# Projections dealt out between the first score cells of a two-layer attention kernel

## The edit

Only phi(0), phi(1) and theta(0) stand before the loop; the other 21 projections are spread over steps 0 to 12. phi and g now go through the two banks of `psO`, theta and the turned g through `psM`. g is transposed one piece per step in steps 13 to 20, where two per step were in 8 to 11. The waits for "all of phi" and "all of x_l" become waits for the chunks that are needed. GpSimd holds x_l(5) to x_l(7) back until the weights are folded. x_h and x_l lie alternately, chunk by chunk. The second run of idling matmuls (`keep_clock`) has 8 calls, where it had 20.

```diff
-    TURN_AT = 8
+    TURN_AT = 13
+    BEFORE = (("phi", 0), ("phi", 1), ("theta", 0))
+    BETWEEN = ((("phi", 2), ("phi", 3)), (("phi", 4), ("phi", 5)), (("phi", 6), ("phi", 7)),
+               (("theta", 1),), (("g", 0), ("g", 1)), (("theta", 2),), (("theta", 3), ("g", 2)),
+               (("g", 3), ("theta", 4)), (("theta", 5),), (("theta", 6), ("g", 4)), (("theta", 7),),
+               (("g", 5), ("g", 6)), (("g", 7),))
+    EARLY_LOW = 5
...
-            for half in range(2):
-                x_h = sb(f"x_h{half}", [P, NCK // 2, KT, CK], F32R, of=early)
-                x_l = sb(f"x_l{half}", [P, NCK // 2, KT, CK], F32R, of=early)
...
+            for c in range(NCK):
+                self.x_h[c] = sb(f"x_h{c}", [P, KT, CK], F32R, of=early)[:]
+                self.x_l[c] = sb(f"x_l{c}", [P, KT, CK], F32R, of=early)[:]
...
         def send(n):
             r, c = divmod(n, ROW_CELLS)
-            if n == 0:
-                sp.wait_ge(self.th_mm, NCK // 2)
-                sp.wait_ge(self.g_mm, NCK // 2)
-            if n == UNIT_CELLS:
-                sp.wait_ge(self.th_mm, NCK)
-                sp.wait_ge(self.g_mm, NCK)
-            if n == 2 * UNIT_CELLS:
+            if c == 0 and r < NCK // 2:
+                sp.wait_ge(self.th_mm, 2 * r + 2)
+                sp.wait_ge(self.g_mm, 2 * r + 2)
+            if c == 0 and r == NCK // 2:
                 sp.wait_ge(self.g_turned, NCK)
...
-        for b in range(2, 6):
-            store_theta(b)
         for n in range(CELLS):
             send(n)
-            if n == 0:
-                store_theta(6)
-            if n == 1:
-                store_theta(7)
+            if 1 <= n < NCK - 1:
+                store_theta(n + 1)
...
         for c in range(NCK):
             pool.wait_ge(self.xh_ready, c + 1)
+            if c == self.EARLY_LOW:
+                pool.wait_ge(self.wl_ready, KT)
             pool.tensor_tensor(self.x_l[c], self.x_raw(c), self.x_h[c].bitcast(F32),
                                ALU.subtract).then_inc(self.xl_ready, 1)
...
         def phi(c):
-            if c >= 4:
-                pe.wait_ge(self.phil_ready, c - 3)
-            project(psA[:, c % 4, :], 1, c).then_inc(self.phi_mm, 1)
+            pe.wait_ge(self.xl_ready, c + 1)
+            if c >= 2:
+                pe.wait_ge(self.phil_ready, c - 1)
+            project(psO[:, c % 2, :], 1, c).then_inc(self.phi_mm, 1)
...
         def scores(n):
-            if n < 2:
-                pe.wait_ge(self.phil_ready, NCK)
-            else:
+            if n < ROW_CELLS:
+                pe.wait_ge(self.phil_ready, 2 * n + 2)
+            if n >= 2:
                 pe.wait_ge(self.evaced, n - 1)
...
-        keep_clock(pe, psM[:, 0, 0:P], sh.grp[:], sh.ident[:], 20)
+        keep_clock(pe, psM[:, 0, 0:P], sh.grp[:], sh.ident[:], 8)
...
         pe.wait_ge(self.wl_ready, KT)
-        pe.wait_ge(self.xl_ready, NCK)
-
-        for c in range(NCK):
-            phi(c)
-        theta(0)
+        for what, c in self.BEFORE:
+            projection(what, c)
         for s in range(CELLS + self.LEAD + 1):
             if s < CELLS:
                 scores(s)
-            if s < NCK:
-                g(s)
-                if s + 1 < NCK:
-                    theta(s + 1)
-            if self.TURN_AT <= s < self.TURN_AT + 4:
-                for i in range(2):
-                    turn_g(2 * (s - self.TURN_AT) + i)
+            for what, c in self.between(s):
+                projection(what, c)
+            if self.TURN_AT <= s < self.TURN_AT + NCK:
+                turn_g(s - self.TURN_AT)
```

More of the change, by code:

```diff
@@ L141, in __init__ @@
             self.x_l = [None] * NCK
-            for half in range(2):
-                x_h = sb(f"x_h{half}", [P, NCK // 2, KT, CK], F32R, of=early)
-                x_l = sb(f"x_l{half}", [P, NCK // 2, KT, CK], F32R, of=early)
-                for c in range(NCK // 2):
-                    self.x_h[half * NCK // 2 + c] = x_h[:, c, :, :]
-                    self.x_l[half * NCK // 2 + c] = x_l[:, c, :, :]
+            for c in range(NCK):
+                self.x_h[c] = sb(f"x_h{c}", [P, KT, CK], F32R, of=early)[:]
+                self.x_l[c] = sb(f"x_l{c}", [P, KT, CK], F32R, of=early)[:]
             self.g_f = sb("g_f", [P, L // P, ROW_CELLS, QB], of=early)
@@ L237, in theta, with between @@
         return self.th_out[:, (b - 2) % self.STAGED, 0, :], self.th_out[:, (b - 2) % self.STAGED, 1, :]
-    def theta_tile(self, b):
-        return self.psA[:, 0, :] if b == 0 else self.psM[:, 1, :]
+    def between(self, s):
+        return self.BETWEEN[s] if 0 <= s < len(self.BETWEEN) else ()
     def x1_tile(self, b, xs):
@@ L390, in project, with projection @@
             for k in range(KT):
-                ins = three_pass(out, self.w_h[:, k, w, :], self.w_l[:, k, w, :], self.x_h[c][:, k, :],
-                                 self.x_l[c][:, k, :], k == 0, k == KT - 1)
+                pe.matmul(out, self.w_h[:, k, w, :], self.x_h[c][:, k, :], start=(k == 0), stop=False)
+                pe.matmul(out, self.w_l[:, k, w, :], self.x_h[c][:, k, :], start=False, stop=False)
+                ins = pe.matmul(out, self.w_h[:, k, w, :], self.x_l[c][:, k, :], start=False, stop=(k == KT - 1))
             return ins
         def phi(c):
-            if c >= 4:
-                pe.wait_ge(self.phil_ready, c - 3)
-            project(psA[:, c % 4, :], 1, c).then_inc(self.phi_mm, 1)
+            pe.wait_ge(self.xl_ready, c + 1)
+            if c >= 2:
+                pe.wait_ge(self.phil_ready, c - 1)
+            project(psO[:, c % 2, :], 1, c).then_inc(self.phi_mm, 1)
         def theta(b):
[L401 to L405, removed]
-        def g(c):
-            if c >= 1:
-                pe.wait_ge(self.g_copied, c)
-            project(psM[:, 0, :], 2, c).then_inc(self.g_mm, 1)
+            if b >= 2:
+                pe.wait_ge(self.thl_ready, b - 1)
+            project(psM[:, b % 2, :], 0, b).then_inc(self.th_mm, 1)
+        def g(c):
+            if c >= 2:
+                pe.wait_ge(self.g_copied, c - 1)
+            project(psO[:, c % 2, :], 2, c).then_inc(self.g_mm, 1)
+        def projection(what, c):
+            if what == "phi":
+                phi(c)
+            elif what == "theta":
+                theta(c)
+            else:
+                g(c)
         def turn_g(i):
-            pe.wait_ge(self.g_copied, NCK)
+            if i == 0:
+                pe.wait_ge(self.g_copied, NCK)
+                pe.wait_ge(self.thl_ready, NCK)
             if i >= 2:
@@ L416, in turn_g @@
             for j in range(QUAD):
-                ins = pe.transpose(psO[:, i % 2, j * P:(j + 1) * P],
+                ins = pe.transpose(psM[:, i % 2, j * P:(j + 1) * P],
                                    self.g_f[:, i * QUAD + j, :, :].rearrange("p c q -> p (c q)"), sh.ident[:])
@@ L441, in weigh_high @@
             u, j = divmod(m, UNIT_QUADS)
-            if m == 0:
-                pe.wait_ge(self.gTl_ready, NCK)
+            if u == 0:
+                pe.wait_ge(self.gTl_ready, j + 1)
             if j == 0 and u >= 2:
@@ L466, in inverse @@
             pe.wait_ge(self.sums, u * 4 + 4)
+            if u == 0:
+                pe.wait_ge(self.gTl_ready, NCK)
             if u >= 1:
@@ L500, in pe @@
             for k in range(KT):
-                ins = pe.matmul(psO[:, 0, w:w + 1], self.w_raw[:, k, w, :], self.ab[:, 1, k:k + 1],
+                ins = pe.matmul(psA[:, 3, w:w + 1], self.w_raw[:, k, w, :], self.ab[:, 1, k:k + 1],
                                 start=(k == 0), stop=(k == KT - 1))
@@ L546, in phi_high @@
             act.wait_ge(self.phi_mm, c + 1)
-            act.activation(self.phi_h[:, tokens(c)], self.psA[:, c % 4, :], ACT.Identity,
+            act.activation(self.phi_h[:, tokens(c)], self.psO[:, c % 2, :], ACT.Identity,
                            bias=self.bias[:, 1:2]).then_inc(self.phih_ready, 1)
@@ L553, in theta_high @@
                 act.wait_ge(self.th_first, 16 * self.AGAIN)
-            act.activation(self.theta(b)[0], self.theta_tile(b), ACT.Identity,
+            act.activation(self.theta(b)[0], self.psM[:, b % 2, :], ACT.Identity,
                            bias=self.bias[:, 0:1]).then_inc(self.thh_ready, 1)
@@ L559, in g_copy, with projection_high @@
             js = slice((c % 2) * (CK // QB), (c % 2 + 1) * (CK // QB))
-            act.activation(self.g_f[:, js, c // 2, :], self.psM[:, 0, :].rearrange("p (k q) -> p k q", q=QB),
+            act.activation(self.g_f[:, js, c // 2, :], self.psO[:, c % 2, :].rearrange("p (k q) -> p k q", q=QB),
                            ACT.Identity, bias=self.bias[:, 2:3]).then_inc(self.g_copied, 1)
+        def projection_high(what, c):
+            if what == "phi":
+                phi_high(c)
+            elif what == "theta":
+                theta_high(c)
+            else:
+                g_copy(c)
         def g_high(i):
@@ L569, in g_high @@
```

(37 more changed lines are left out.)

## What the kernel has to compute

```python
# x: (4, 256, 64, 64) f32, L = 4096 tokens, 128 channels inside the attention
x = x + L0(group_norm(x))
x = x + L1(group_norm(x))

def L0(x):
    s = xf * sigmoid(mean * cfc0 + std * cfc1)
    theta = theta_w @ s + theta_b          # 128 x 4096
    phi   = phi_w @ s + phi_b
    g     = g_w @ s + g_b
    attn  = softmax(theta.T @ phi)         # 4096 x 4096
    return s + out_w @ (g @ attn.T) + out_b
```

## Baseline

| | |
|---|---|
| Time, median of 3 | 607.56 us (606.75 to 608.71) |
| Profiled execution | 609.67 us, span of the slowest core 607.9 us |
| Busy share of the span | PE 91%, DVE 76%, ACT 65%, POOL 61% |
| 36 to 80 us: PE busy | 9.00 of 9, 13.44 of 15, 10.00 of 10, 10.00 of 10 us |
| 80 to 100 us | PE 13.74 of 20 us, DVE 16.59, granted clock 0.91, DMA share 0.66 |
| 100 to 150 us | PE 42.95 of 50 us, DVE 41.71, granted clock 0.97, DMA share 0.93 |
| 150 to 500 us | PE 341.37 of 350 us, DVE 291.85, granted clock 0.99, DMA share 0.84 |
| One evacuation of a cell (DVE, L755) | 1203 ns |
| One turn of a cell (DVE, L765) | 1235 ns |

### Profiler output for the unedited kernel

One profiled execution on the slowest core, in us unless ns is written; L12 is line 12 of the kernel. 1 busy time (PEld: TensorE's weight loads), 2 busy tenths in 40 slices (PEclk: granted clock), 3 DMA queues, 4 the chain that ended last, 5 costly groups with the idle time before them and its releaser, 6 DMA issues.

```text
span 607.9 us, 9410 instructions; the slowest of 8 cores (601.8 to 607.9 us)
## 1 busy us (share of the span) xinstructions
PE 550.9 (91%) x3320; PEld 485.0 (80%) x3320; DVE 465.0 (76%) x744; ACT 396.8 (65%) x615; POOL 372.4 (61%) x206
## 2 busy tenths in 40 slices
PE   0498976889999999999999999999988899999994
PEld 0487855678998998998998989999976778988973
DVE  4833479968989988988998988998982156577668
ACT  4233455757887787787788787788785435556554
POOL 6800000667898887897887888889799943323210
PEclk9999998989999999999999999999998979999998
DMA  8200356899987888898898899888797700000003
GB/s 229 82 2 4 135 173 155 192 191 209 198 199 184 227 212 207 217 220 195 216 215 198 215 207 219 224 210 194 181 224 163 236 1 1 1 2 2 0 1 138
DMA packets 36207, 92.39 MB, mean 152 GB/s; under 512 B 9152, under 2 KB 10816, under 8 KB 36160
## 3 DMA queue, kind: packets, MB, share of 16 engines
q1 hardware_dynamic: 36160, 91.79, 62.5%
HBM read 16.26 MB, written 8.39 MB: 41 GB/s over the span
## 4 chain that ended last, share of the span: by engine, by line
PE 74%; DVE 8%; SPq 5%; POOL 4%; DMA 3%; ACT 2%; issue 2%; DVEq 0%; ACTq 0%
PE psA L383 9%; PE psA L387 9%; PE psA L384 9%; PE psO L449 8%; PE psO L460 8%; PE psO L451 8%; PE l_ps L1057 5%; POOL pT L367 4%; PE l_ps L1047 3%; SPq L275 3%; PE l_ps L1100 2%; PE psM L387 2%; DVE cells L765 2%; PE psM L383 2%; DMA pT<-cells 2%
## 5 line engine op out<-in xcount | busy, mean ns | idle before, releaser
L367 POOL TENSOR_TENSOR pT<-pT,ph 128x1024 fp32r<-128x1024 f32 x104 | 249.3, 2411 | 126.4 <-ACT ph L586 126.4
L755 DVE TENSOR_SCALAR_CACHE_REDUCE cells<-psA 128x1024 f32<-128x1024 f32 x128 | 154.0, 1203 | 28.2 <-PE psA L387 18.4
L765 DVE STREAM_TRANSPOSE cells<-cells 128x1024 f32<-128x1024 f32 x128 | 158.1, 1235 | 4.4 <-ACT cells L542 4.3
L586 ACT ACTIVATE ph<-pT 128x1024 fp32r<-128x1024 f32 x104 | 110.2, 1060 | 71.3 <-PE psO L451 50.9
L542 ACT ACTIVATE cells<-cells,nm 128x1024 f32<-128x1024 f32 x128 | 145.6, 1138 | 8.5 <-DVE nm L760 8.5
L449 PE MATMUL psO<-ph,gT_h 128*128 128x256 f32 x512 | 129.0, 285 | 3.6 <-ACT ph L586 3.6
L451 PE MATMUL psO<-ph,gT_l 128*128 128x256 f32 x512 | 127.9, 282 | 0.0
L383 PE MATMUL psA<-phi_h,th 128*128 128x512 f32 x256 | 103.6, 405 | 12.8 <-DVE cells L755 11.3
L449 PEld LDWEIGHTS psO<-ph,gT_h 128*128 128x128 f32 x512 | 97.3, 190 | 10.2 <-ACT ph L586 5.5
L387 PE MATMUL psA<-phi_l,th 128*128 128x512 f32 x256 | 102.3, 400 | 0.0
L451 PEld LDWEIGHTS psO<-ph,gT_l 128*128 128x128 f32 x512 | 97.2, 190 | 5.2
(11 more groups left out here) (191 smaller groups left out, 819.8 us busy)
## 6 DMA issues: line engine op xcount, KB each, us to landing
pT<-cells SPq DMA_DIRECT2D x512, 128.0 KB, 3.1
cells<-in_x SPq DMA_DIRECT2D x8, 512.0 KB, 10.7
xr<-in_x SPq DMA_DIRECT2D x8, 512.0 KB, 5.4
th_d<-th_out SPq DMA_DIRECT2D x6, 512.0 KB, 2.6
th<-th_d SPq DMA_DIRECT2D x6, 512.0 KB, 5.7
x_d<-xr SPq DMA_DIRECT2D x6, 512.0 KB, 3.3
l_xs<-x_d SPq DMA_DIRECT2D x6, 512.0 KB, 9.2
out_y<-l_xs SPq DMA_DIRECT2D x3, 512.0 KB, 2.9
```

What stands on the lines that cost most here:

```text
L367: ins = pool.tensor_tensor(p, p.bitcast(F32), high.bitcast(F32), ALU.subtract)
L586: ins = act.activation(self.ph[:, m % 2, :, :].rearrange("p k (a q) -> p a k q", q=QB), self.turned(u, at).bitcast(F32), ACT.Copy)
L755: ts_(self.cell(n), self.score_tile(n), 1.0, None, ALU.mult, ALU.max, accum_out=self.mx[:, r % 2, c:c + 1]).then_inc(self.evaced, 1)
L765: dve.transpose(self.cell(n), self.cell(n)).then_inc(self.flipped, 1)
```

## Measured

Change in run time: -2.2%.

The changed kernel takes 594.93 us, the median of 4 runs (593.86 to 595.33), where the kernel before takes 607.56 (606.75 to 608.71). The ratio is 0.9779 with a 95% interval of 0.9762 to 0.9796: 2.2% faster, which is 13.4 us by the ratio and 12.6 us between the two medians. The profiled execution's slowest core spans 593.2 us, and 607.9 before.

The account below looks back on a forecast made before the run. TensorE is 97.5% busy from 150 us on with unchanged work, so how early the loop reaches that state counts. 12.6 us by cell 17 - 2 + 4.5 = 15.1 us gained: 592.5 us, between 587 and 599.

Parts of the forecast that it names:

- The gate 5.1 us earlier by the hold-back: Front: with x_l(5) to x_l(7) held back, GpSimd is done at 19.5 us, two tiny VectorE operations take 0.4 us.
- 3.5 us more by 8 idling calls instead of 20: Front: 16 idling matmuls take 3 us; the first projection starts at 27.0 us, where it was 35.66.
- a way to lose 29 us over 144 matmuls: Projections, strongest way to slower: lower TensorE clock, 0.43 us per matmul, ending at 621 us; chance of slower 0.04.
- 3 us of wait at theta(0): Before cell 17: a new TensorE wait of 3 us, as theta(0)'s low parts compete with GpSimd's late subtractions.
- Three new waits of 1.56 us at cells 1 to 3: Score cells 1 to 3: TensorE waits for the phi just projected, 1.56 us each, 4.7 us together.
- 1.5 us of waits in steps 4 to 12: Loop steps 4 to 12: about 1.5 us; TensorE needs 2.75 or 4.1 us a step, VectorE 2.4 to 3.2.
- 5 us in steps 13 to 16: Loop steps 13 to 16: 5 us of new TensorE waits, as VectorE takes 3.1 us there.
- 58.4 us up to cell 17: First projection to cell 17: 24 projections and 17 cells, 6 matmuls each at 0.23 us, 56.4 us; four turns 2 us.
- forecast 99.6: Score cell 17: starts at 99.6 us after front, matmuls and waits, where it was 112.22; 12.6 us gained.
- 2 us back by the four later turns: After cell 17: the four later turns of g give back 2 us of the gain.
- 4.5 us won at the stall of cell 21: Cell 21: of the 5.47 us stall, 4.5 us should go, as VectorE makes cells at over 3 us each.
- the 15.1 us forecast: Whole kernel: total gain, summed as 12.6 us by cell 17, less 2 for turns, plus 4.5 at the stall.

## Afterwards

### Why the prediction was right, and which steps of it missed

The time was forecast at 592.5 us, between 587 and 599, and is 594.9 us. The total came out; of its steps several missed, and their errors cancel.

The main cause of the gain is two small parts of the diff. Holding three GpSimd subtractions back gave alone 0.9891 of the time (601.9 us). Turning g one piece a step, five steps later, gave alone 0.9914 (603.7 us). The two together, with the projections in their old order and 20 idling calls, have a median span of 592.15 us on the dies (groups of four cores) at full clock, where the whole change has 591.8 (591.45 with 20 calls) and the kernel before 604.6.

**The gate 5.1 us earlier by the hold-back: right.** The two tiny VectorE operations took 0.34 us instead of 4.67, and the matmul behind them started at 21.40 us instead of 26.51. With the subtractions put back early the 4.67 us came back, and with the hold-back alone the kernel took 601.9 us. The operations held up read their two tensors from SBUF, as GpSimd's subtraction does. The Trainium skill, page SBUF — State Buffer, section "SBUF: two separate sides", says that VectorE operations with two SBUF inputs, or in a 2-port mode, and a GpSimd instruction exclude each other for the whole instruction on a shared pair of ports, the former if the GpSimd instruction reads SBUF. The trace agrees: the 4.67 us for two 128x1 operations ended at 26.46 us, with GpSimd's last subtraction (26.44).

**3.5 us more by 8 idling calls instead of 20: this step failed.** The first projection did start at 27.02 us, as forecast, but hardly because of the shorter idling. The 40 idling matmuls were not a fixed 7.6 us: they took 6.1 to 7.6 us on the eight cores of the kernel before, and only 4.7 to 6.9 with the earlier gate. So with 20 calls kept the first projection came at 28.3 us already, where the kernel before had 34.3, and with 8 at 27.0 (medians of eight cores): 1.3 us, not 3.5. That was lost again. Behind the 16 idling matmuls and twelve narrow bias matmuls the granted clock was 0.53 from 28.3 to 31.7 us, eight or nine projection matmuls started 0.43 us apart, and 1.4 to 1.6 us went back. With 20 calls it was 1.00 from 28 to 32 us. The first score came at 34.1 to 34.9 us with 8 calls and at 33.5 to 35.7 with 20, and the times were 0.9774 and 0.9766 of the kernel before: no difference. In a second profile with 8 calls two of eight cores kept the full clock, and there the first score came at 32.9 us; what decides it stays open. The prediction had named the half clock as a way to lose 29 us over 144 matmuls; it came, over eight or nine. The Trainium skill, page TensorE: Matmul & The Clock Gate, section "What's actually happening", calls the throttled state the default, which activity releases. The profile of the changed kernel agrees so far as it shows two levels, 0.50 (1.2 GHz) and 1.00 (2.4 GHz), and at the first projections the lower one was seen only behind the shorter idling.

**3 us of wait at theta(0), since its low parts compete with GpSimd: twice too much.** The wait is 1.56 us, as before the change. The low parts beside GpSimd's late subtractions take 0.75 us, as without them; they read PSUM and one SBUF tensor.

**Three new waits of 1.56 us at cells 1 to 3, which need the phi just projected: right**, all three to the hundredth.

**1.5 us of waits in steps 4 to 12 and 5 us in steps 13 to 16: too much.** No wait over 0.25 us stands in steps 4 to 12, and 2.3 us (1.52 and 0.79) in steps 13 to 16. The matmuls themselves had been put at 58.4 us up to cell 17 and took about 60, the half clock not counted. (The sum is itself 0.2 us short: 41 times 6 matmuls at 0.23 us are 56.6 us, not 56.4.) Cell 17 started at 97.13 us, forecast 99.6: 5.7 us less of waits, against 1.6 us of half clock and 1.6 us more of matmuls. The lead there was 15.1 us, forecast 12.6.

**2 us back by the four later turns, 4.5 us won at the stall of cell 21: both off.** From cell 17 to cell 22 the lead of the scores fell from 15.1 to 11.8 us, 3.3 us instead of 2. Past the stall it rose to 14.9 us, 3.1 us instead of 4.5. Together that is -0.2 us, where +2.5 had been forecast. So the 15.1 us forecast and the 14.9 us measured at cell 40 agree because 2.5 us too little ahead of cell 17 and 2.7 us too much behind it cancel: that is luck.

**What the sum hid.** The prediction compared all of the new order with all of the old, and so it never asked what the dealing of the projections adds to the later, spread turns. It adds about 1 us at most (0.7 us by the spans of the dies, with the same 20 calls): the waits that the dealt projections fill (TensorE idle 0.6 to 1.1 us a cell at cells 8 to 13, 5.4 us) are nearly as many microseconds as the three new waits that they make (5.2 us). The total came right because the spread turns had been priced within it.

**The last 2 us.** 15.1 us were forecast, 14.7 is the difference of the two profiled spans, and 13.4 us what the ratio makes. The rows of before came from its slowest core, whose first score started at 49.74 us, where the other seven stood at 47.7 to 48.8; the changed kernel has 34.1 to 34.9 on all eight. By the medians of the eight cores the lead at cell 40 is 13.3 us, and 14.9 on the slowest: reading one slow core overstated the gain by 1.6 us.

### What to carry to other kernels

Look for tiny VectorE operations on the critical path that last exactly as long as a GpSimd instruction beside them, and move the GpSimd work that isn't yet needed behind them: three added lines gave half of this gain. When two things are moved at once (projections and turns), price each with the other in place; here one alone removed the waits, and the other mostly replaced them. Where TensorE's short waits come from two kinds of VectorE work in one step, moving one kind later and spreading it over twice as many steps can be worth more than filling the waits; and follow the longest wait back over all engines first, as here it ended at the store of theta, 3.75 us of waiting on ScalarE that a later step avoids without any spreading. Read starts from the median of the cores and not from the slowest alone.

### What the runs showed of the hardware that I had not expected

The kernel before ran at mean granted clocks of 0.97 to 0.99 on three occasions and mostly of 0.87 to 0.92 on another chip, where it took 642.7 us instead of 608. In the changed kernel with 20 idling calls the granted clock there was 0.83 from 200 to 400 us on the slowest core, and 1.00 in the first 30 us.

Operations of 128x2 elements on VectorE are held up in the steady loop too. In the changed kernel beside GpSimd's subtractions:

```profile
100.13 1.86 DVE L799 TENSOR_TENSOR inv_l<-dsum,inv_h 128x2 fp32r<-128x2 f32 x1
...
122.45 2.38 DVE L796 CAST inv_h<-dsum 128x2 fp32r<-128x2 f32 x1
```

Both ended within 0.03 us of the end of a GpSimd subtraction that had started before them (101.98 and 124.80 us). The same two operations took 0.17 and 0.15 us at 145.02 us, with GpSimd idle, and at 148.24 us, as a GpSimd instruction ended. I didn't try to move them.
